# Graph layer on one core: the apply matmuls of a step start four slots later, their sum is added a step later, and fewer columns are kept

## What was changed

Four things are changed. The apply of step i-1 opens at slot 4 of step i and ends in slot 29, where before it went from slot 0 to slot 27. The count tiles are spread over 27 slots of a step instead of 30. VectorE adds the sum of an apply at the start of the step after, behind the loads of that step's registers, where before it was added ahead of the last window add of the same step. And a step's table of counts has 140 and 98 columns instead of 144 and 106; of them 30 instead of 44 are zeroed, between tiles 3 and 4 instead of before tile 0.

```diff
-NC = {15: 144, 10: 106}
-SLACK = 22
+NC = {15: 140, 10: 98}
+SLACK = 15
 CLEAR = {n: v - 2 * SLACK for n, v in NC.items()}
+CLEARED_AT = 4
...
-APPLY = [min(NT * PARTS, NT * PARTS * k // (SPS * J - 2)) for k in range(SPS * J + 1)]
+APPLY_FROM = 4
+COUNTS_TO = SPS * J - 3
+APPLY = [max(NT * PARTS * (k - APPLY_FROM) // (SPS * J - APPLY_FROM), 0) for k in range(SPS * J + 1)]
...
                 def clear(i):
                     n = TILES[i]
-                    if i >= 2:
-                        act.wait_ge(applied, i - 1)
...
-                    if c == 0:
+                    if c == 0 and i >= 2:
+                        act.wait_ge(applied, i - 1)
+                    if c == CLEARED_AT:
                         act.wait_ge(cleared, i + 1)
-                    else:
+                    if c > 0:
                         act.wait_ge(copied, k)
...
                 for i in range(STEPS):
-                    clear(i)
                     offs = offsets(i)
                     for c in range(TILES[i]):
+                        if c == CLEARED_AT:
+                            clear(i)
                         copy_counts(i, c, None if c == 0 else offs[c - 1])
...
-                    m = (n + 1) // SPS - 1
+                    m = n // SPS - 1
                     if m >= 1:
                         dve.wait_ge(apply_added, m)
...
                     dve.wait_ge(subs_added, n)
+                    if i >= 1:
+                        dve.wait_ge(apply_added, i)
                     o = acc[:, 1, ds(base, NC[TILES[i]])]
...
                     first = bases(sub_base[0:1, i * SPS:(i + 1) * SPS], ...)
                     offs = bases(tile_off[0:1, i, 1:TILES[i]], ...)
+                    if i >= 2:
+                        add_apply(i - 2, bases_before[0], i * SPS)
+                    bases_before = (bases_before[1], first[0])
                     for p in range(SPS):
                         n = i * SPS + p
-                        for c in range(TILES[i] * p // SPS, TILES[i] * (p + 1) // SPS):
+                        for c in range(TILES[i] * p * J // COUNTS_TO, min(TILES[i] * (p + 1) * J // COUNTS_TO, TILES[i])):
...
-                        if p == SPS - 1 and i > 0:
-                            add_apply(i - 1, last_base, n)
                         add_sub(n, first[ORDER[COUNTED[i]][p]])
...
-                add_apply(STEPS - 1, last_base, SUBS)
+                for i in range(STEPS - 2, STEPS):
+                    add_apply(i, bases_before[i - STEPS], SUBS)
...
-                            for c in range(TILES[i] * at // slots, TILES[i] * (at + 1) // slots):
+                            for c in range(TILES[i] * at // COUNTS_TO, min(TILES[i] * (at + 1) // COUNTS_TO, TILES[i])):
                                 count(TILE0[i] + c)
                             if i > 0:
-                                if at == 0:
+                                if at == APPLY_FROM:
                                     open_apply(i - 1)
                                 apply(i - 1, APPLY[at], APPLY[at + 1])
```

More of the change, by code:

```diff
@@ L71 @@
 PARTS = 3
-NC = {15: 144, 10: 106}
-SLACK = 22
+NC = {15: 140, 10: 98}
+SLACK = 15
 CLEAR = {n: v - 2 * SLACK for n, v in NC.items()}
 CB = max(NC.values())
+CLEARED_AT = 4
+assert all((CLEARED_AT + 1) * (CW - 1) < v for v in CLEAR.values())
 ESLOTS = 5
@@ L736, in _ @@
                     count_hot(k)
-                last_base = None
+                bases_before = (None, None)
                 for i in range(STEPS):
@@ L755, in _ @@
                         own_term(i // 2)
-                    last_base = first[0]
-                add_apply(STEPS - 1, last_base, SUBS)
+                for i in range(STEPS - 2, STEPS):
+                    add_apply(i, bases_before[i - STEPS], SUBS)
                 base = dve.value_load(tail_first[0:1, 0:1], min_val=0, max_val=N - 1)
@@ L931, in _ @@
                 pe.wait_ge(h_ready, NCH)
-                slots = SPS * J
                 for i in range(STEPS):
```

## The computation

```python
h = jnp.maximum(_layernorm(x, axis=-1), 0.0)
agg_src = jax.ops.segment_sum(h[src], dst, num_segments=6250)
agg_edge = jax.ops.segment_sum(edge_attr_128, dst, num_segments=6250)
out = x + relu(concatenate([h, agg_src, agg_edge], axis=1) @ W.T + b)
```

## Baseline

| | before |
|---|---|
| time, median of 3 runs | 738.93 us (737.75 to 740.79) |
| profiled execution: time, span | 741.34 us, 739.5 us |
| TensorE busy | 612.6 us (83%) |
| VectorE, ScalarE, GpSimd busy | 402.5, 316.8, 480.7 us |
| granted TensorE clock, mean | 0.937 |
| matmuls of the apply (L925), 3822 | 341.1 us busy, 48.8 us idle before them |
| clearing of `counts` (L499), 26 | 53.1 us busy |

### Profiler output for the unedited kernel

One profiled execution on the slowest core, in us unless ns is written; L12 is line 12 of the kernel. 1 busy time (PEld: TensorE's weight loads), 2 busy tenths in 40 slices (PEclk: granted clock), 3 DMA queues, 4 the chain that ended last, 5 costly groups with the idle time before them and its releaser, 6 DMA issues.

```text
span 739.5 us, 20359 instructions
## 1 busy us (share of the span) xinstructions
PE 612.6 (83%) x7786; PEld 574.3 (78%) x7786; DVE 402.5 (54%) x1480; ACT 316.8 (43%) x440; POOL 480.7 (65%) x481
## 2 busy tenths in 40 slices
PE   1002788998989989989899898988898989989997
PEld 0001678898889888988889888988898889888887
DVE  4995535635446456465464555635635546455317
ACT  3925434524434445254353453434524534345300
POOL 7374777777777777777676776766667777675000
PEclk9999889999899999999999999989999999999999
DMA  9046555655556556565555556555655566555057
GB/s 231 2 152 202 154 148 150 184 149 152 166 158 165 154 164 173 148 169 152 151 165 143 165 156 171 145 140 143 176 143 147 164 163 162 145 150 148 20 144 205
DMA packets 79118, 113.14 MB, mean 153 GB/s; under 512 B 23575, under 2 KB 50047, under 8 KB 79019
## 3 DMA queue, kind: packets, MB, share of 16 engines
q1 hardware_dynamic: 56645, 65.85, 30.6%
q0 software_dynamic: 21904, 44.88, 23.5%
q10 hardware_dynamic: 470, 1.06, 0.6%
HBM read 103.75 MB, written 8.00 MB: 151 GB/s over the span
## 4 chain that ended last, share of the span: by engine, by line
PE 75%; DVE 11%; DMA 4%; POOL 3%; issue 3%; ACT 3%; DVEq 1%; ACTq 0%; SPq 0%; POOLq 0%
PE apply_ps L925 30%; PE win_ps L892 24%; PE count_ps L910 12%; PE win_ps L898 5%; POOL gathered L419 3%; ACT counts L512 2%; DVE hot_code L695 2%; PE turn_ps L831 2%; DMA h<-x 1%; DVE offs_far L600 1%; DMA parts<-x 1%; DVE stats L544 1%; PE count_ps L983 1%; PE count_ps L984 1%; DVE gathered L625 1%
## 5 line engine op out<-in xcount | busy, mean ns | idle before, releaser
L419 POOL DMA_INDIRECT gathered<-h_table,gather_idx x455 | 440.6, 968 | 173.7 <-issue 136.1
L925 PE MATMUL apply_ps<-counts,parts 128*128 128x144 bf16 (+1 forms) x3822 | 341.1, 226 | 48.8 <-DVE acc L721 47.5
L512 ACT CAST counts<-count_ps 128x600 f32 (+1 forms) x325 | 223.9, 689 | 355.9 <-PE count_ps L910 355.3
L925 PEld LDWEIGHTS apply_ps<-counts,parts 128*128 128x128 bf16 x3822 | 280.2, 106 | 80.0 <-issue 49.6
L892 PE MATMUL win_ps<-hot,edge_rows 128*128 128x64 f32 x1560 | 272.9, 289 | 7.5 <-issue 7.5
L892 PEld LDWEIGHTS win_ps<-hot,edge_rows 128*128 128x128 f32 x1560 | 230.9, 205 | 8.6 <-issue 7.8
L728 DVE TENSOR_TENSOR counts<-counts,count_ps 128x50 f32 x299 | 110.1, 368 | 203.1 <-ACT counts L512 197.2
L910 PE MATMUL count_ps<-hot_code,hot_lo 128*128 128x325 bf16 x650 | 154.8, 322 | 1.6 <-DVE counts L728 1.5
L695 DVE TENSOR_SCALAR hot_code<-iota_h,code_t 128x650 bf16<-128x650 f16 x325 | 130.1, 400 | 0.0
L694 DVE TENSOR_SCALAR hot_lo<-iota_h,lo_t 128x128 bf16<-128x128 f16 x325 | 85.6, 263 | 72.1 <-PE count_ps L910 59.7
L898 PE MATMUL win_ps<-hot,gathered 128*128 128x64 bf16 x1365 | 85.0, 197 | 4.5 <-DMA gathered<-h_table,gather_idx 4.5
(11 more groups left out here) (87 smaller groups left out, 220.6 us busy)
## 6 DMA issues: line engine op xcount, KB each, us to landing
edge_rows<-edge_attr SPq DMA_DIRECT2D x156, 320.0 KB
gathered<-h_table,gather_idx POOLq DMA_INDIRECT x455
h_table<-parts SPq DMA_DIRECT2D x5, 768.0 KB
out<-h SPq DMA_DIRECT2D x12, 256.0 KB
h<-x SPq DMA_DIRECT2D x5, 512.0 KB, 9.8
h_table<-parts SPq DMA_DIRECT2D x1, 576.0 KB
edge_rows<-dst ACTq DMA_DIRECT2D x1, 390.0 KB
edge_rows<-src ACTq DMA_DIRECT2D x1, 390.0 KB
```

Of the source, the lines that this page charges most:

```text
L419: pool.indirect_dma_start(gathered[:, slot, j, :], None, h_dram, bass.IndirectOffsetOnAxis(ap=gather_idx[:, g, j:j + 1], axis=0)).then_inc ...
L512: act.copy(o.rearrange("p (a q) w -> p a q w", a=2), count_ps[:, 2 * (k % 2):2 * (k % 2) + 2, 0:HALF].rearrange("p a (q w) -> p a q w", w= ...
L925: last = pe.matmul(apply_ps[:, 0:n], parts[:, m // PARTS, m % PARTS, :], counts[:, i % 2, m // PARTS, 0:n], start=m == 0, stop=m == NT * P ...
```

## A guess before measuring

The prediction took TensorE to bound the loop of 26 steps. 16 us more waiting less 10 us for fewer columns gave +6 us: 745 us, range 733 to 757, with chance 0.55 of slower.

## On the chip

Change in run time: +4.8%.

The change makes the kernel slower: 774.77 us (774.16 to 776.34, 4 runs) against 739.86 us (737.75 to 741.53, 4 runs), a ratio of 1.0478 with a 95% interval of 1.0441 to 1.0515. The direction was forecast; the size, +35 us, was not (+6 us, at most 757).

What follows compares the result with a forecast made beforehand.

Steps and rivals of the forecast that it cites:

- The add waits for the loads, and TensorE has only four slots to fill: At step start, the moved add releases TensorE 4.9 us (3.5 without own term) after its last matmul, against 1.5 us of slots.
- The wait moves and grows from 47.5 to 64 us: TensorE's wait for VectorE's add: 12 x 3.4 + 12 x 1.8 + about 1.4 us, so 16 us lost.
- Fewer columns give back 10 us: In the apply matmuls, 12 x 1911 columns fewer at 0.43 ns each save 10 us.
- The sum has only these two terms: Over the whole kernel, 16 us lost in waits and 10 us given back by columns make +6 us.
- The way to the faster side: the add lands within the four slots, about 690 us: VectorE's queue passes the loads during earlier work, so waits and columns both fall away; faster by over 0.5% had chance 0.23.

## Afterwards

### Why the prediction had the direction and missed the size

The main cause: VectorE's add of the apply, which releases TensorE's next apply, was put behind the step's register loads, and TensorE pays for that twice, in idle time (its wait grew by 23.4 us) and in clock (some 19 us of the 34.9 that the change cost). With nothing but the add put ahead of the loads, the changed kernel took 696.41 us instead of 774.77.

- *The add waits for the loads, and TensorE has only four slots to fill.* Right. The prediction read 4.18 us in the kernel before, from the last window add to the first instruction behind the loads, and took the moved add to start just behind that. In the changed kernel it starts 4.41 us after the window add. One detail is off: the prediction took 0.68 us off for steps without VectorE's own-term add (its add of `turn_ps` into `h`, in every second step), but that add runs beside the register loads, which take 4.0 us in such a step. What shortens the others is their loads, 3.5 or 2.3 us.
- *The wait moves and grows from 47.5 to 64 us.* Right in kind, and a little small: 70.9 us, 23.4 us more instead of 16. The waits of the even steps were nearly all of 3.6 to 3.7 us, where 3.4 were forecast; those of the odd steps mostly 2.7 and 1.5 us by turns, where 1.8 were.
- *Fewer columns give back 10 us.* Near. With the columns and the smaller clearing alone the kernel before became 3 to 8 us faster by its times, its apply matmuls were busy 9 us less, and TensorE in all 8 us less.
- *The sum has only these two terms.* This step failed: a term was missing. The sum of these two as the profiles have them is 23.4 - 8 = 15 us, where the span grew by 33.7. The prediction held the price of TensorE's work constant, and the granted clock (the share of TensorE's full speed) fell from 0.937 to 0.909, so that the time at the lower of its two levels, 1.2 GHz, rose from 93 to 141 us. Behind a wait of 3.65 us the changed kernel was granted 0.50 in the following six microseconds, and the kernel before 0.57 in the four that follow a wait of 1.8 us.
- *Is the clock a cause, or only something that goes along?* It is a cause. When needless matmuls filled most of the changed kernel's wait, VectorE's add came as late as ever (4.42 us behind the window add), but the clock stood at 0.998 and the kernel took 726.12 us instead of 774.77. The same in the kernel before gave 710.19 us instead of 737.38. With both filled the difference of the two kernels is 15.9 us, about what these two terms give, where unfilled it is 34.9: the clock makes up some 19 us of it. One microsecond at 1.2 GHz cost 0.36 and 0.38 us in the two fillings. These prices are net, since the filled kernels waited a little longer elsewhere: with that added back, 9.3 and 7.4 us as an estimate from the rows of waits, they are 0.42 and 0.47. The 48 us more are then worth 18 to 23 us, and the sum is 33 to 38 us, beside the 33.7 measured. A check without these prices: TensorE's busy time grew by 8.7 us, though fewer columns alone take 8 off, so its work took some 17 us longer at the lower clock.
- The Trainium skill prices this in "TensorE: Matmul & The Clock Gate", section "Terms": the penalty is about the throttled time times one minus the granted share of pulses. By it the 48 us more, at half the pulses, would cost 24 us, an estimate. The runs give 18 to 23, so they agree with it roughly and lie below it.
- *The way to the faster side: the add lands within the four slots, about 690 us.* It did not happen. The loads do start beside VectorE's earlier work, but they are longer than it: the queue spends 2.83 us more in them after the own-term add has ended. But the price of that case was nearly right: with the add ahead of the loads the kernel took 696.41 us, which is luck: TensorE then waited 20.9 us for joins that the loads made late, where the prediction had all these waits gone, and the clock, which it did not count, gave back an estimated 17 us (93 us at 1.2 GHz in the kernel before, 48 in this one, at 0.37 each).
- Not the cause: the later opening of the apply and its 26 slots instead of 28. They are also in the changed kernel with the add put ahead of the loads (696.41 us), which is 5.5% (5.0% to 6.1%) faster than before.

### To carry to other kernels

The register loads kept VectorE's queue from everything behind them, and a page that counts only the datapath showed VectorE as idle (3.12 us ahead of the add): put what another engine waits for ahead of such loads, and see what then stands behind them. Where TensorE bounds the kernel, price a new wait with the clock behind it too: read the granted clock of the stretch after a wait of that kind in the kernel before, and count it as a term of its own. Read it over several steps, for not every wait was followed by a lower clock. Whether a lower clock is a cause can be tested by filling the wait with needless matmuls and leaving everything else in its place.

### What the runs showed of the hardware

I had not expected that useless work makes a kernel faster: 984 more matmuls of 128 columns made the changed kernel 48.7 us faster, and 720 more made the kernel before 27 us faster. Nor had I expected that a wait of 1.45 us could be followed by a lower clock (0.55 from 306 to 309 us, with the add ahead of the loads). Its length alone does not decide: in the changed kernel five waits of 1.5 us were each followed by six microseconds at 1.00. What else decides, no run here shows. Loading 6 registers kept VectorE's queue for 0.8 or 1.4 us, 14 registers for 3.2 us and 9 registers for 0.9 or 2.1 us; why the same number of registers has two prices stays open.
